# ViT tower: the second embedding part through ScalarE's DMA queue, small transfers behind it

### What does this kernel compute?

```python
# x: (16, 3, 96, 96), patches of 16: 36 tokens an image and a class token, width 256
tok = einsum('bnd,de->bne', patchify(x, 16), W) + b          # 768 -> 256
h = concatenate([cls, tok], axis=1) + pos_embedding
h = layernorm(h) * gamma + beta
h = h + attention(layernorm(h))    # 16 heads, a decaying and a plain half, mixed, then Wo
h = h + moe(layernorm(h))          # 32 experts of 128, the best 4 of each token, gated by a sigmoid
```

### Which lines change?

Part 1 of the embedding is issued from ScalarE's queue, ahead of `rows`, which now stands ahead of `bias`. ScalarE runs a tiny activation after its DMA issues. The two row products stand after part 2 in TensorE's order, instead of after part 1.

```diff
+BESIDE = 1
...
+        first_table = sb("first_table", [1, 2])
...
             for i, (a, z) in enumerate(EMBED_PARTS):
-                sp.dma_start(embed_in[:, a:z], dram[f"embed{i}"]).then_inc(embed_landed[i], 16)
+                if i != BESIDE:
+                    sp.dma_start(embed_in[:, a:z], dram[f"embed{i}"]).then_inc(embed_landed[i], 16)
...
         def _(act):
+            a, z = EMBED_PARTS[BESIDE]
+            act.dma_start(embed_in[:, a:z], dram[f"embed{BESIDE}"]).then_inc(embed_landed[BESIDE], 16)
+            act.dma_start(rows[:], dram["rows"]).then_inc(rows_landed, 16)
             act.dma_start(bias_in[:], dram["bias"]).then_inc(bias_landed, 16)
-            act.dma_start(rows[:], dram["rows"]).then_inc(rows_landed, 16)
             for i, (a, z) in enumerate(((0, SLOT), (SLOT, T))):
                 act.dma_start(gam_bet[a:z].rearrange("t a d -> t (a d)"),
                               dram["gam_bet"].to_broadcast([z - a, 2 * D])).then_inc(gb_landed[i], 16)
+            act.wait_ge(zeros_done, 1)
+            act.activation(first_table[:], f32(zeros[0:1, 0:4]), ACT.Copy)
             act.wait_ge(rows_landed, 16)
...
                 if i == 1:
                     keep_clock(2, EMBED_IDLE_BANK)
+                if i == len(EMBED_PARTS) - 2:
                     pe.wait_ge(rows_lo, 1)
```

### What does the profiler show before the change?

How to read it: one execution, slowest core, us unless ns; L and a number is a source line. 1 busy time by engine, 2 the same in 40 slices (tenths; PEclk the granted TensorE clock), 3 DMA queues, 4 the chain that set the end, 5 groups by cost and what they waited for, 6 DMA issues and landing times.

```text
span 59.0 us, 1232 instructions; the slowest of 8 cores (57.1 to 59.0 us)
## 1 busy us (share of the span) xinstructions
PE 52.4 (89%) x393; PEld 38.1 (65%) x393; DVE 24.8 (42%) x66; ACT 24.6 (42%) x41; POOL 39.5 (67%) x28
## 2 busy tenths in 40 slices
PE   0997996998899999798999999999999999999900
PEld 0315243684599875565866666669697987999800
DVE  1000004377489588863170368875124402350020
ACT  0000193007154979939891572178063560240000
POOL 4940000031999796999999999999999999900000
PEclk9999999999999999999999988888899999999999
DMA  0399999999999997999999999941000000000002
GB/s 0 69 333 125 264 269 324 325 345 331 333 327 303 324 347 258 336 308 289 297 272 356 317 347 336 361 189 44 0 0 0 0 11 0 0 0 0 0 0 51
DMA packets 3921, 11.49 MB, mean 195 GB/s; under 512 B 609, under 2 KB 1154, under 8 KB 3916
## 3 DMA queue, kind: packets, MB, share of 16 engines
q1 hardware_dynamic: 3680, 11.16, 59.9%
q10 hardware_dynamic: 236, 0.26, 2.0%
HBM read 11.35 MB, written 0.08 MB: 194 GB/s over the span
## 4 chain that ended last, share of the span: by engine, by line
PE 64%; DVE 11%; DMA 9%; issue 6%; ACT 1%; POOL 1%; ACTq 1%; DVEq 1%; POOLq 0%
DMA rows<-in_rows 9%; PE ps L624 7%; PE ps L625 7%; PE ps L629 7%; PE ps L455 6%; PE ps L457 6%; PE ps L456 6%; PE ps L642 4%; PE ps L516 3%; PE ps L652 3%; PE ps L526 2%; PE ps L451 2%; PE ps L546 2%; DVE row_max L747 2%; PE ps L586 2%
## 5 line engine op out<-in xcount | busy, mean ns | idle before, releaser
L851 POOL TENSOR_TENSOR wide_lo<-raw,wide_hi 128x1024 fp32r<-128x1024 f32 x15 | 35.2, 2373 | 0.9 <-ACT wide_hi L371 0.9
L371 ACT ACTIVATE wide_hi<-raw 128x1024 fp32r<-128x1024 f32 x15 | 15.6, 1051 | 5.4 <-DMA raw<-in_wide 4.8
L846 POOL TENSOR_TENSOR rstd<-veps,neg_half 74x1 f32<-74x1 f32 x3 | 1.6, 546 | 10.4 <-DVE veps L706 8.6
L451 PE MATMUL ps<-zeros 128*128 128x512 bf16 x20 | 7.2, 477 | 1.6 <-DVE zeros L693 1.6
L455 PE MATMUL ps<-wide_hi,hid_t_hi 128*74 128x256 f32 x28 | 8.1, 290 | 0.0
L456 PE MATMUL ps<-wide_lo,hid_t_hi 128*74 128x256 f32 x28 | 7.9, 283 | 0.0
L457 PE MATMUL ps<-wide_hi,hid_t_lo 128*74 128x256 f32 x28 | 7.9, 283 | 0.0
L624 PE MATMUL ps<-wide_hi,x2t_hi 128*74 128x512 f32 x16 | 6.9, 429 | 0.0
L625 PE MATMUL ps<-wide_lo,x2t_hi 128*74 128x512 f32 x16 | 6.6, 416 | 0.0
L822 DVE TENSOR_TENSOR hid_t_lo<-ps,hid_t_hi 128x296 fp32r<-128x296 f32 x7 | 3.2, 465 | 7.8 <-ACT hid_t_hi L432 7.8
L432 ACT ACTIVATE hid_t_hi<-ps 128x296 fp32r<-128x296 f32 x7 | 2.8, 417 | 8.0 <-PE ps L642 8.0
(11 more groups left out here) (98 smaller groups left out, 72.6 us busy)
## 6 DMA issues: line engine op xcount, KB each, us to landing
raw<-in_wide SPq DMA_DIRECT2D x16, 512.0 KB, 16.8
w_qk<-in_w_qk SPq DMA_DIRECT2D x1, 768.0 KB, 8.7
embed_in<-in_embed SPq DMA_DIRECT2D x2, 336.0 KB, 4.8
w_v<-in_w_v SPq DMA_DIRECT2D x1, 512.0 KB, 12.9
embed_in<-in_embed SPq DMA_DIRECT2D x2, 168.0 KB, 6.4
w_o<-in_w_o SPq DMA_DIRECT2D x1, 256.0 KB, 11.7
gam_bet<-in_gam_bet ACTq DMA_DIRECT2D x1, 128.0 KB, 6.4
const<-in_const SPq DMA_DIRECT2D x1, 69.5 KB, 6.9
```

Of the source, the lines that this page charges most:

```text
L371: act.activation(wide[0][:, i % SPLIT], raw[:, i % RAW], ACT.Copy).then_inc(wide_hi, 1)
L451: pe.matmul(ps[:, bank, :], zeros[:, 0:P], zeros[:], start=True, stop=True)
L851: pool.tensor_tensor(wide[1][:, i % SPLIT], raw[:, i % RAW], f32(wide[0][:, i % SPLIT]), ALU.subtract).then_inc(wide_lo, 1)
```

### How long did it take before?

| what | before |
|---|---|
| median of 3 runs (lowest to highest) | 60.49 us (60.31 to 60.51) |
| the profiled execution: its time, span of its slowest core | 60.55 us, 59.0 us |
| spans of the 8 cores | 57.1 to 59.0 us |
| TensorE matmuls busy | 52.4 us (89%) |
| GpSimd busy | 39.5 us (67%) |
| VectorE, ScalarE busy | 24.8 us, 24.6 us |
| chain that ended last | PE 64%, DVE 11%, DMA 9%, issue 6% |

### What happened to the run time?

The edit cost 3.5% of the run time.

The changed kernel takes 62.66 us (median of 4 runs, 62.41 to 62.80) against 60.50 us for the one before: a ratio of 1.0352, with an interval of 1.0302 to 1.0403. It is 2.2 us slower.

A forecast was written before the change was run, and what follows sets the result against it. The prediction took the embedding's sum, near 11.0 us, to bound everything after it. Part 0 at 5.5 us, 2.6 to 8.1 and about 2.6 more gave 10.7, a gain of 0.3 to 0.4: 60.15 us, range 59.5 to 61.2.

The forecast's parts named there:

- A shift of the sum reaches the end one for one: After the embedding's sum, ready near 11.0 us: norms, attention and experts follow in series, so any shift reaches the end unchanged.
- The waits for the rows and for part 1 go: TensorE's embedding waits: rows (0.48 us, until 9.59) and part 1 (weight load idle until 7.58 us) were to disappear.
- Part 0 starts at about 5.5 us: Start of the embedding: sharing engines with 344 KB more delays part 0 by up to 1.0 us, estimated 0.7.
- The upper level comes by 8.1 us: TensorE in the embedding: part 0's four instructions and two zero products take 2.6 us at the lower clock, then it rises.
- From part 1 to the sum about 2.6 us at the upper level: Rest of the embedding: part 1, two zero products, part 2, rows and part 3 take about 2.6 us, ending at 10.7.
- The way to the other side: Embedding: idle gap grows from 0.49 to about 1.2 us, lower level throughout, end 1.1 us later, 61.6 us; slower: 0.27.

### Why was the prediction wrong?

It forecast 60.15 us and a gain; the kernel went from 60.50 to 62.66.

The main cause: fetched beside part 0, part 1 makes part 0 land about 1.6 us later (TensorE starts on it at 6.30 us in the mean of the cores, against 4.74, and at 7.38 on the two latest), and TensorE, idle for 0.9 to 3.1 us in that time, then runs a third of the embedding's slab products or more at 1.2 GHz instead of 2.4 GHz on six of eight cores. So the late start is not made up for by the waits that went: from part 0 to the sum the cores took 5.92 us in the mean, against 6.00 before. The latest sum comes at 13.77 us instead of 11.80. With part 1 put back in the first queue and all else of the change kept, the kernel took 60.45 us beside 60.54; a wait for part 1 ahead of part 0 in the old kernel, which gives a late start without the second queue, cost 4.8%; and six more zero products in the changed kernel, which keep TensorE at work until part 0 is there or nearly so, brought it to 61.19 us in the median of ten runs, with part 0 as late as ever (6.84 us in the mean).

Point by point:

- *A shift of the sum reaches the end one for one.* This held, and a little came on top: from the sum to the end a core took 47.0 to 47.3 us after the change and, at full clock, 46.7 to 46.8 before.
- *The waits for the rows and for part 1 go.* They went, but they were worth nothing. With the table load early, the rows first and no second queue, the rows were ready 3 us sooner and the kernel took 60.45 us beside 60.54; from part 0 to the sum it took 6.06 us in the mean with the rows' wait gone and 6.00 with it. On the three cores with the latest sums the lower level took the time that the wait gave back, on the five others a wait for a later part. The prediction had counted the removed waits as time gained, and had read them on one core whose sum was ready at 11.13 us; the core with the latest sum before, at 11.80, waited for neither.
- *Part 0 starts at about 5.5 us.* This term was mis-sized. The price of 344 KB more ahead of its last packet was taken at 346 GB/s, at most 1.0 us, and put at 0.7. Part 0 started 1.56 us later in the mean and at 7.38 us on the two latest cores. Near the 5.5 came only one core of each pair of neighbours (5.21, 5.53, 5.58 and 6.18 us), where the engines moved 279 to 313 GB/s between 3 and 6 us; the other core of each pair had 201 to 241, and part 0 at 6.47 to 7.38. The kernel before had 218 to 268 on all eight. The Trainium skill, DMA: Bandwidth & Descriptors, section Issuing engines are not separate DMA queues, says that transfers started from different engines run on the same 16 DMA engines and interleave, and that a second issuer saves only issue time. The trace of the slowest core agrees: engines 0.91 to 0.99 busy at 237 GB/s, and the first part later with a second one beside it. That a core's neighbour matters was no part of the prediction, and why the two of a pair differ stays open.
- *The upper level comes by 8.1 us.* This is the step that failed. On the slowest core the pace stayed that of 1.2 GHz until about 12 us, so that parts 0, 1 and 2 took 0.48 us and more an instruction. The prediction had the level come once four instructions and two zero products were done, 2.6 us behind part 0's start, as on the one core whose rows it used. The eight cores before already took 4.91 to 6.75 us from part 0 to the sum, and after the change 4.30 to 7.30. The length of the idle stretch does not by itself say which core has which level: cores idle for 1.25 and 1.86 us began part 0 at the upper one, cores idle for 0.89 and 1.20 us at the lower.
- *From part 1 to the sum about 2.6 us at the upper level.* Too short as well: the two cores that had the upper level throughout took 2.97 and 3.11 us. With that the forecast's own 8.1 us end at 11.1 to 11.2 and not at 10.7, and nothing is gained against 11.0 even if every other step holds.
- *The way to the other side* named what happened, a longer idle stretch and TensorE at the lower level through the embedding, and was given about one chance in four. Its 61.6 us was added up too low: eight instructions at 0.2 us more, and two zero products at 0.43 instead of 0.22 us, put 2.0 us on the forecast's 10.7, a sum at 12.7 us and about 62.2 us in all, against 62.66 measured.

The Trainium skill, TensorE: Matmul & The Clock Gate, Part 1, section What's actually happening, says that the lower clock is the default and that activity lifts it. The traces agree: zero products of 512 columns came 0.43 us apart at the start of every core and about 0.22 us later, and where 2.67 us of idle followed a level already raised, the granted clock fell to 0.50.

### What carries over to other kernels?

Fetched side by side so that neither would be waited for, two parts here made the first one later; where the first consumer waits for part one, try it alone first. An idle stretch ahead of TensorE cost its whole length here, although two waits behind it were gone, because what followed ran at half pace on most cores; so price a late start by rows at the lower level, and on every core, since one late core of eight sets the time. Before counting a wait as gain, look whether the core that is latest has it. And a few products on zeros that bridge the stretch are cheap: they took back about two thirds of this loss.

### What did the runs show of the hardware that had not been expected?

- With a second large transfer at the head of ScalarE's queue the neighbouring cores 0 and 1, 2 and 3, 4 and 5, 6 and 7 move bytes at unequal rates: in each of the four kernels of this case that have one, and in each of their four pairs, one core's DMA engines moved 266 to 328 GB/s between 3 and 6 us and the other's 190 to 245. The four kernels with all embedding parts in SyncE's queue had 210 to 272 on every core.
- The granted clock can read 1.00 while the pace is that of 1.2 GHz: on the slowest core after the change the windows up to 15 us say 1.00, and the four instructions of part 0 take 1.96 us there against 1.06 on another core. The Trainium skill, TensorE: Matmul & The Clock Gate, Part 1, section Seeing it yourself, warns that the records of this clock have been seen to be unreliable; these windows agree.
- Six zero products more in the kernel before, which delay part 0 to 6.46 us in the mean from 4.74, made it 0.7% faster (0.9934, 0.9895 to 0.9974). In the profiled executions the mean sum comes later, at 11.15 us instead of 10.74, but the latest one at 11.46 instead of 11.80: the cores lie closer together, and the slowest counts.
- One program, one set of transfers, and part 0 started between 5.21 and 7.38 us on different cores of one execution.
